# A graph kernel's output stage: loops written out, two buffers per tile, bias and relu moved to other engines

## What was changed

The loop over chunks is written out in full on every engine. The W_o1 product alternates between PSUM banks 0 and 1, the W_o2 product between banks 2 and 3, and the softplus parts alternate between two buffers each. relu(z) is now a fourth activation of ScalarE, written in place in PSUM; VectorE adds the logarithm to it there. The bias b_o2 no longer is a VectorE pass: TensorE first writes it into the bank by an f32 product with `first_row` (ones in row 0, zeros elsewhere), 512 columns wide, and the four W_o2 products accumulate on it. VectorE adds the residual in place in `inv` and writes the statistics straight to their place, so both copies go. At the end VectorE also makes `shift` = -mean times factor, and normalises two tiles of each chunk; ScalarE does the other two with an Identity activation that has scale and bias. A store waits for both.

```diff
-        x_b = G[:, 3, CHUNK:2 * CHUNK]
...
-        y_b = x_b
+        abs_o, exp_o, log_o = ([G[:, 2 * k + u, c * CHUNK:(c + 1) * CHUNK] for u, c in at] for k, at in
+                               ((0, [(0, 0), (0, 1)]), (0, [(1, 0), (1, 1)]), (1, [(0, 0), (0, 1)])))
...
-                with sp.Fori(0, FULL_TILES // CT, 1) as k:
-                    sp.wait_ge(s_norm, k + 1)
-                    sp.dma_start(out[chunk(k), :].rearrange("(t p) d -> p t d", p=P),
-                                 x1[:, bass.ds(k * CT, CT), :]).then_inc(s_out, 16)
-                sp.wait_ge(s_norm, CHUNKS)
+                for k in range(FULL_TILES // CT):
+                    for half in range(2):
+                        sp.wait_ge(s_norm[half], k + 1)
+                    sp.dma_start(out[k * CHUNK:(k + 1) * CHUNK, :].rearrange("(t p) d -> p t d", p=P),
+                                 x1[:, k * CT:(k + 1) * CT, :]).then_inc(s_out, 16)
+                sp.wait_ge(s_norm[0], CHUNKS)
...
-            def out_softplus_parts(k, first=False):
+            def out_softplus_parts(k):
+                s = k % 2
                 act.wait_ge(s_o1, k + 1)
-                act.activation(m_b, PX[:, 0, :], ACT.Abs, bias=bo1_col[:, 0:1]).then_inc(s_oa, 1)
-                act.wait_ge(s_oa, 3 * k + 1)
-                act.activation(t_b, m_b, ACT.Exp, scale=-1.0).then_inc(s_oa, 1)
-                act.wait_ge(s_oa, 3 * k + 2)
-                if not first:
-                    act.wait_ge(s_osp, k)
-                act.activation(xres, t_b, ACT.Ln, bias=1.0).then_inc(s_oa, 1)
-
-            out_softplus_parts(0, first=True)
-            with act.Fori(1, CHUNKS, 1) as k:
+                act.activation(abs_o[s], PX[:, s, :], ACT.Abs, bias=bo1_col[:, 0:1]).then_inc(s_oabs, 1)
+                act.wait_ge(s_oabs, k + 1)
+                act.activation(exp_o[s], abs_o[s], ACT.Exp, scale=-1.0).then_inc(s_oexp, 1)
+                act.activation(PX[:, s, :], PX[:, s, :], ACT.Relu, bias=bo1_col[:, 0:1]).then_inc(s_oq, 1)
+                act.wait_ge(s_oexp, k + 1)
+                if k >= 2:
+                    act.wait_ge(s_osp, k - 1)
+                act.activation(log_o[s], exp_o[s], ACT.Ln, bias=1.0).then_inc(s_oln, 1)
+
+            for k in range(CHUNKS):
                 out_softplus_parts(k)
             act.wait_ge(s_var, 2)
             act.activation(std[:, :], veps[:, :], ACT.Sqrt).then_inc(s_std, 1)
+            act.wait_ge(s_shift, 1)
+            for k in range(FULL_TILES // CT):
+                for t in range(CT // 2, CT):
+                    last = act.activation(x1[:, k * CT + t, :], x1[:, k * CT + t, :], ACT.Identity,
+                                          bias=shift[:, k * CT + t:k * CT + t + 1],
+                                          scale=rstd[:, k * CT + t:k * CT + t + 1])
+                last.then_inc(s_norm[1], 1)
...
             def out_hidden(k):
-                pe.matmul(PX[:, 0, :], wo1[:, :], agg[:, 0, chunk(k)], start=True, stop=True).then_inc(s_o1, 1)
-
-            def out_product(k, first=False):
+                if k >= 2:
+                    pe.wait_ge(s_osp, k - 1)
+                pe.matmul(PX[:, k % 2, :], wo1[:, :], agg[:, 0, k * CHUNK:(k + 1) * CHUNK],
+                          start=True, stop=True).then_inc(s_o1, 1)
+
+            def out_product(k):
+                if k >= 2:
+                    pe.wait_ge(s_oy, k - 1)
+                bank = PX[:, 2 + k % 2, :]
+                pe.matmul(node_rows(bank), first_row[:, :], bo2_bc[:, :].unsqueeze(1).to_broadcast([P, CT, D]),
+                          start=True, stop=True, skip_group_check=True)
                 pe.wait_ge(s_osp, k + 1)
-                if not first:
-                    pe.wait_ge(s_oy, k)
                 for t in range(CT):
-                    mm = pe.matmul(PX[:, 3, t * D:(t + 1) * D], sp_b[:, 0, t * P:(t + 1) * P], wo2[:, :],
-                                   start=True, stop=True)
+                    mm = pe.matmul(bank[:, t * D:(t + 1) * D], sp_b[:, k % 2, t * P:(t + 1) * P], wo2[:, :],
+                                   start=False, stop=True, skip_group_check=True)
                 mm.then_inc(s_o2, 1)
 
             out_hidden(0)
-            pe.wait_ge(s_oa, 1)
-            pe.wait_ge(s_ot, 1)
             out_hidden(1)
-            out_product(0, first=True)
-            with pe.Fori(1, CHUNKS - 1, 1) as k:
-                pe.wait_ge(s_oa, 3 * k + 1)
-                pe.wait_ge(s_ot, k + 1)
-                out_hidden(k + 1)
+            for k in range(CHUNKS):
                 out_product(k)
-            out_product(CHUNKS - 1)
+                if k + 2 < CHUNKS:
+                    out_hidden(k + 2)
...
-            def statistics(k):
-
-
-                for t in range(CT):
-                    last = dve.bn_stats(st4[:, t, :], y_b[:, t * D:(t + 1) * D])
-                last.then_inc(s_bn, 1)
-                dve.wait_ge(s_bn, 2 * k + 1)
-                dve.tensor_copy(stats[:, bass.ds(k * CT, CT), :], st4[:, :, :])
-                dve.tensor_copy(inv[:, chunk(k)], y_b).then_inc(s_bn, 1)
-                dve.wait_ge(s_bn, 2 * k + 2)
...
-            def out_softplus(k, first=False):
-                if not first:
-                    dve.wait_ge(s_osp, k)
-                dve.wait_ge(s_oa, 3 * k + 1)
-                dve.tensor_scalar(r_b, PX[:, 0, :], bo1_col[:, 0:1], 0.0, ALU.add, ALU.max).then_inc(s_ot, 1)
-                dve.wait_ge(s_ot, k + 1)
-                dve.wait_ge(s_oa, 3 * k + 3)
-                if not first:
-                    dve.wait_ge(s_o2, k)
-                dve.scalar_tensor_tensor(out=sp_b[:, 0, :], in0=r_b, scalar=-LOG2, in1=xres,
+            def out_softplus(k):
+                s = k % 2
+                dve.wait_ge(s_oq, k + 1)
+                dve.wait_ge(s_oln, k + 1)
+                if k >= 2:
+                    dve.wait_ge(s_o2, k - 1)
+                dve.scalar_tensor_tensor(out=sp_b[:, s, :], in0=PX[:, s, :], scalar=-LOG2, in1=log_o[s],
                                          op0=ALU.add, op1=ALU.add).then_inc(s_osp, 1)
 
             def out_rows(k):
                 dve.wait_ge(s_o2, k + 1)
-                yk = y_b.rearrange("p (t d) -> p t d", d=D)
-                dve.tensor_tensor(out=y_b, in0=inv[:, chunk(k)], in1=PX[:, 3, :], op=ALU.add).then_inc(s_oy, 1)
+                y = inv[:, k * CHUNK:(k + 1) * CHUNK]
+                dve.tensor_tensor(out=y, in0=y, in1=PX[:, 2 + k % 2, :], op=ALU.add).then_inc(s_oy, 1)
                 dve.wait_ge(s_oy, k + 1)
-                dve.tensor_tensor(out=yk, in0=yk, in1=bo2_bc[:, :].unsqueeze(1).to_broadcast([P, CT, D]),
-                                  op=ALU.add).then_inc(s_y2, 1)
-                dve.wait_ge(s_y2, k + 1)
-                statistics(k)
-
-            out_softplus(0, first=True)
-            with dve.Fori(1, CHUNKS, 1) as k:
+                for t in range(CT):
+                    last = dve.bn_stats(stats[:, k * CT + t, :], x1[:, k * CT + t, :])
+                last.then_inc(s_bn, 1)
+
+            out_softplus(0)
+            for k in range(1, CHUNKS):
                 out_softplus(k)
                 out_rows(k - 1)
             out_rows(CHUNKS - 1)
+            dve.wait_ge(s_bn, CHUNKS)
             inverse_std(1)
-            with dve.Fori(0, FULL_TILES // CT, 1) as k:
-                normalise(k, CT).then_inc(s_norm, 1)
-            normalise(FULL_TILES // CT, 1).then_inc(s_norm, 1)
+            dve.scalar_tensor_tensor(out=shift[:, :], in0=mean[:, :], scalar=-1.0, in1=rstd[:, :],
+                                     op0=ALU.mult, op1=ALU.mult).then_inc(s_shift, 1)
+            for k in range(FULL_TILES // CT):
+                normalise(k, CT // 2).then_inc(s_norm[0], 1)
+            normalise(FULL_TILES // CT, 1).then_inc(s_norm[0], 1)
```

More of the change, by code:

```diff
@@ L160, in build @@
         rstd = sb("rstd", [P, CHUNKS * CT])
+        shift = sb("shift", [P, CHUNKS * CT])
         x1 = inv[:, :].rearrange("p (t d) -> p t d", d=D)
@@ L390, in build @@
         s_o1 = sem("o1_ready")
-        s_oa = sem("o_act_step")
+        s_oabs, s_oexp, s_oq, s_oln = (sem(f"o_{n}_ready") for n in ("abs", "exp", "relu", "log"))
         s_osp = sem("o_softplus")
@@ L394, in build @@
         s_oy = sem("residual_added")
-        s_y2 = sem("y2_ready")
-        s_norm = sem("rows_normed")
+        s_shift = sem("shifts_ready")
+        s_norm = [sem(f"rows_normed{i}") for i in range(2)]
         s_out = sem("rows_out")
```

## The program it belongs to

```python
def ssp(t):
    return jax.nn.softplus(t) - LOG2
agg = jax.ops.segment_sum(x_ij, idx_i, num_segments=n_atoms)       # (6250, 128)
out = ssp(agg @ W_o1 + b_o1) @ W_o2 + b_o2
...
x = _layernorm(x + out, axis=-1)
```

## The kernel as it stood

| | us |
|---|---|
| median of 3 runs (lowest, highest) | 4712.81 (4708.33, 4713.27) |
| the profiled execution: time, span | 4714.74, 4713.0 |
| output stage: first W_o1 product, `inverse_std` begins, normalising begins (from the span's start) | 4621.41, 4689.85, 4693.57 |
| VectorE, PE, ScalarE busy in 4628 to 4683 (55 us) | 45.22, 34.13, 22.18 |
| one chunk: the four statistics (L1779) in the timeline; the softplus sum (L2028) and the Exp activation (L965), mean | 0.87; 0.692, 0.630 |
| the last store is issued at | 4709.30 |

### One profiled run, no edit

How to read it: one execution, slowest core, us unless ns; L and a number is a source line. 1 busy time by engine, 2 the same in 40 slices (tenths; PEclk the granted TensorE clock), 3 DMA queues, 4 the chain that set the end, 5 groups by cost and what they waited for, 6 DMA issues and landing times.

```text
span 4713.0 us, 99308 instructions
## 1 busy us (share of the span) xinstructions
PE 3467.7 (74%) x23379; PEld 2916.6 (62%) x23379; DVE 2854.4 (61%) x7761; ACT 1583.0 (34%) x2582; POOL 3266.3 (69%) x3415
## 2 busy tenths in 40 slices
PE   6666777777677777777667667677589888888874
PEld 4666666676566666666556666666455566666663
DVE  5676665555456666666445544545544577777777
ACT  3222322222222332223222222222265555556502
POOL 6766777777577777777577777777467777777700
PEclk8878888878788888888888888888855799999997
DMA  7766777777577777777455555555333566667661
GB/s 256 166 162 166 180 184 181 185 174 182 131 176 183 184 184 183 183 182 179 134 147 145 146 147 147 146 146 147 110 90 93 140 170 167 171 164 175 165 164 54
DMA packets 730468, 752.60 MB, mean 160 GB/s; under 512 B 123684, under 2 KB 631997, under 8 KB 730259
## 3 DMA queue, kind: packets, MB, share of 16 engines
q0 software_dynamic: 146432, 382.32, 30.0%
q1 hardware_dynamic: 474066, 315.98, 28.2%
q10 hardware_dynamic: 109888, 53.39, 4.0%
HBM read 584.33 MB, written 166.98 MB: 159 GB/s over the span
## 4 chain that ended last, share of the span: by engine, by line
POOL 27%; issue 25%; DMA 15%; DVE 12%; PE 11%; DVEq 4%; SPq 3%; ACT 2%; POOLq 0%; ACTq 0%
POOL G L703 22%; DMA G<-B_table,idx 6%; DMA A_table<-node_w 5%; POOL sorted_messages L706 5%; DMA sorted_messages<-G,idx 3%; PE PO L1014 3%; PE PX L1209 2%; PE PX L1261 1%; DVE M L1975 1%; PE PT L1272 1%; DVE M L1640 1%; DVE hotT L1603 1%; SPq L478 1%; DVEq L1982 1%; DVEq L1616 1%
## 5 line engine op out<-in xcount | busy, mean ns | idle before, releaser
L703 POOL DMA_INDIRECT G<-B_table,idx x2496 | 2391.0, 958 | 872.1 <-issue 730.4
L1014 PE MATMUL PO<-hot,M 128*128 128x126 f32 x9984 | 1516.1, 315 | 398.4 <-ACT M L831 395.0
L1014 PEld LDWEIGHTS PO<-hot,M 128*128 128x128 f32 x9984 | 1431.3, 228 | 481.2 <-ACT M L831 419.0
L1640 DVE TENSOR_TENSOR M<-PX,G 128x1024 f32<-128x1024 f32 x624 | 763.4, 1223 | 747.6 <-DMA G<-B_table,idx 581.0
L831 ACT ACTIVATE M<-M 128x1024 f32<-128x1024 f32 x624 | 659.7, 1057 | 1567.8 <-DVE M L1640 1540.7
L706 POOL DMA_INDIRECT sorted_messages<-G,idx x832 | 809.0, 972 | 271.3 <-issue 210.9
L1034 PE MATMUL PX<-A,hotT 126*128 126x256 bf16 x2496 | 421.7, 296 | 229.5 <-DVE M L1640 204.8
L1272 PE MATMUL PT<-M,hT 128*128 128x128 f32 x2496 | 366.3, 293 | 104.8 <-DVE agg L1991 71.1
L1034 PEld LDWEIGHTS PX<-A,hotT 126*128 126x128 bf16 x2496 | 250.2, 106 | 309.1 <-issue 173.4
L1272 PEld LDWEIGHTS PT<-M,hT 128*128 128x128 f32 x2496 | 315.9, 199 | 153.1 <-issue 71.4
L1622 DVE TENSOR_TENSOR agg<-agg,PO 128x84 f32 (+1 forms) x624 | 158.8, 254 | 273.6 <-issue 160.7
(11 more groups left out here) (210 smaller groups left out, 3727.5 us busy)
## 6 DMA issues: line engine op xcount, KB each, us to landing
rel<-relative_targets SPq DMA_DIRECT2D x834, 126.0 KB
hT<-sorted_messages SPq DMA_DIRECT2D x312, 258.0 KB
sorted_messages<-inv ACTq DMA_DIRECT2D x404, 129.0 KB
G<-B_table,idx POOLq DMA_INDIRECT x2496
A<-A_table SPq DMA_DIRECT2D x624, 63.0 KB
A_table<-node_w SPq DMA_DIRECT2D x98, 192.0 KB, 4.1
sorted_messages<-G,idx POOLq DMA_INDIRECT x832
B_table<-node_w SPq DMA_DIRECT2D x98, 128.0 KB, 4.1
```

Of the source, the lines that this page charges most:

```text
L703: pool.indirect_dma_start(out=G[:, u, j * H:(j + 1) * H], out_offset=None, in_=B_d[l][:, :], in_offset=at).then_inc(s_G[u], 16)
L1014: mm = pe.matmul(PO[:, s, h * WIN3:(h + 1) * WIN3].rearrange("p (r w) -> p r w", r=3), M[:, s, j * H + h * P:j * H + (h + 1) * P], hot[:, ...
L1640: dve.tensor_tensor(out=M[:, u % 2, :], in0=PX[:, 0:2, :].rearrange("p b f -> p (b f)"), in1=G[:, u, :], op=ALU.add).then_inc(s_add, 1)
```

## Forecast, written ahead of the run

ScalarE and a chain over two rounds were to bound the output stage's rounds; 25 us saved there plus 3 at normalising and stores, less 1 for gaps, gave 4686 us, 80% range 4680 to 4701.

## Timing with the edit

The kernel now needs 0.69% less time.

| | before | after |
|---|---|---|
| median us (lowest, highest) | 4711.43 (4708.33, 4713.27), 4 runs | 4679.74 (4676.53, 4684.96), 4 runs |
| span of the profiled execution | 4713.0 | 4682.0 |
| first W_o1 product starts | 4621.41 | 4623.43 |
| 13 chunks, to the first line of `inverse_std` | 68.44 | 39.69 |
| factors, to the first normalised tile | 3.72 | 3.50 |

The ratio after to before is 0.9931, with a 95% interval from 0.9918 to 0.9943: 31.7 us faster. (With a fourth execution, the median of the kernel before is 4711.43 us and no longer 4712.81.) The two traces add up: 28.75 + 0.22 + 4.05 = 33.0 us gained from the first W_o1 product on, less 2.0 us by which that product started later, is the 31.0 us between the spans.

The account below looks back on a forecast made before the run.

Parts of the forecast that it names:

- VectorE and the single buffers set the round of 5.02 us: Output stage before the change: VectorE and single buffers bound each round, 5.02 us from relu to relu, 13 rounds 68.4 us.
- ScalarE and the chain of two rounds set rounds of 2.95 us: Output stage after: ScalarE (2.75 us) and a 5.7 us two-round chain set 2.95 us rounds, 12 taking 35.4 us.
- the first softplus: Start of the output stage after the change: about 4.6 us until the first softplus.
- the last rows: End of the output stage's rounds after the change: 3.5 us for the last rows, within 43.5 us.
- the normalising and stores: End of the kernel: normalising is halved but the stores then bind; 3 us saved against 19.4 us before.
- the 1 us set aside for gaps: Whole saving: 1 us taken off the 28 us sum for gaps.
- the prediction's own parts for the tail: Normalising and stores: 10.5 us of pure transfer plus some 5 us for first tiles, start and landing.
- The strongest way to no gain is the clock: Output-stage rounds: at granted clock 0.50 TensorE sets 5.2 us or more, about 4712 us; 4722 with gaps; alternating, 4698.

## Review

### Why the direction was right and the forecast saving too small

**The main cause.** The output stage became 33.0 us shorter between the two traces. Taken first, writing the loops out gives 12.0 of these (8.9 in the chunks, 2.8 at the stores, 0.3 at the factors): with only that done to the old kernel it took 4691.63 us, against 4705.88 on the same chip. Most of the rest, 19.0 us in the chunks, comes from VectorE's lighter work together with the second buffers. With the buffers doubled and VectorE's passes left in place, a round was 4.29 us with VectorE busy for 19.21 of 20 us, the same as with the loops written out alone. With the passes moved and one buffer each, it was 4.44; with both it is 2.69 on average. The last 2 us are 1.3 at the stores, from the second engine that normalises, and 0.9 in the chunks, which the second buffers gave with VectorE's passes left in place, mostly at the start. Two things stay open: the loops were not put back into the changed kernel, so their share is what they cost in the old one; and one buffer each was run only with the relu in place in PSUM, which holds the bank until the sum (with the relu elsewhere, an estimate from that trace is 3.1 us a round).

**"VectorE and the single buffers set the round of 5.02 us."** Part of the story. Of it, 0.72 us was idle time of VectorE that belonged to the loop: 0.45 at its end and the rest at waits inside. The larger part was visible as 0.48 us of idle time after VectorE's own instruction, and the prediction gave it no term. Since the prediction built the new round from its parts, this did not spoil the sum, but it left out what gave 12.0 of the 33.0 us.

**"ScalarE and the chain of two rounds set rounds of 2.95 us."** This is the step that failed, for the chain only by its size. The chain of sum, W_o2 product, W_o1 product and four activations was estimated at 5.7 us for two rounds by adding up whole durations (two products of 1.12, 2.75 for the activations, 0.69 for the sum), and the 2.85 us a round were then raised to 2.95. It measures 5.34 from sum to sum. The four activations take 2.44 us from the first start to the last end and not 2.75: their durations are 2.58 together, and their records overlap. The two products take 2.06 and not 2.24, and two short waits add 0.15. Twelve rounds took 32.3 us and not 35.4. That the chain sets the round was shown: leaving out the bias product (TensorE's product that writes b_o2 into the bank) left the round at 2.70 us, and moving the W_o1 product ahead of the W_o2 product cut it to 2.61, or 2.34 without the bias product. It does so by a hair, since TensorE's three products alone need 2.61, and TensorE was busy for 19.87 of 20 us. ScalarE, which the prediction named beside the chain, does not: it set the round only at 2.34, with the other two limits out of its way.

**The smaller terms** erred to the same side: the first softplus 4.4 us and not 4.6, the last rows 3.0 and not 3.5, the factors 0.2 less, the normalising and stores 4.05 us saved and not 3, and the 1 us set aside for gaps was not needed. The stores do bind, as predicted: the transfer engines are busy for 0.99 of the time at 286 GB/s, and the prediction's own parts for the tail, 10.5 and 5 us, come to 15.5 where 15.38 was measured; it counted 3 us saved where they gave 3.9. Of the 4.05 us, 2.8 come from the loops and 1.3 from the two engines, so the second engine at the normalising is the least of the parts. Adding 3.1, 0.2, 0.5, 0.2, 1.0 and 1.0 gives 6.0, the gap between the 27 us forecast and the 33.0 that the traces show. All allowances leaned the same way. That the median then lay 0.3 us under the range and not inside it is chance: single executions of the changed kernel lie between 4676.5 and 4685.0 us.

**"The strongest way to no gain is the clock."** It did not come: the granted clock is 1.00 through the rounds, with TensorE busy for 19.87 of 20 us. In the kernel before it swung, with a W_o1 product of 1.12 us in one round and 2.07 in another. With the bias product left out the clock was 1.00 in the steady rounds too, but it fell to 0.50 for about 3 us near the start, after TensorE had waited 2.48 us for the first sum, and one round took 3.70 us. The same fall, after the same wait, shows with the bias product left out and the W_o1 product moved. With the bias product in that gap the wait was 1.62 us and the clock stayed at 1.00, in either order of the products. So the added product may have helped the clock at the start; with one trace of each kernel this is not shown. The prediction's argument against this rival, that the new order leaves TensorE few gaps, is what the rounds show.

### What to carry to other kernels

Where an engine's idle time follows its own instruction inside a loop, write the loop out before moving any work: here that alone gave 12 of 33 us. Before taking work off the busiest engine or doubling buffers, work out the round that the other limit leaves: here either alone left it at 4.29 and 4.44 us, and both together gave 2.69. For the new round, take the chain from the start of its first record to the start of the same record when the chain comes round again, as adding up durations counts overlaps twice, and then look at the order of the instructions on each engine of that chain: one product moved ahead of another took the round from 2.7 to 2.6 us here.

### What was not expected of the hardware

The loops cost 0.72 us a round of idle time on VectorE (5.01 us a round in the loop, 4.29 written out; all engines' loops were written out at once, so how much is its own loop's was not parted). The Trainium skill's page "Advanced Engine Details and Errata", section "Control Flow Timing", gives about 108 ns for a compare-and-branch and 51 ns for a branch; these traces show 0.48 us instead of 0.03 at the loop's end, more than the two together, and 0.19 us instead of 0.04 at a wait for the instruction before. Which instructions of the loop take the rest was not tested.

A busy TensorE is not always granted the full clock: in the filter stage, at 3500 us of the kernel before, it was busy for 18.66 of 20 us and was granted 0.50, the lower of its two levels, while the output stage was granted 1.00 at 19.87 of 20 after the change, and also at 13.74 of 20 with one buffer each. The Trainium skill's page "TensorE: Matmul & The Clock Gate", Part 1, says that activity releases the throttle; the output stage after the change agrees, the filter stage does not, and what differs between the two was left open.

In the eighth chunk VectorE started the sum 0.48 us after its last input, the logarithm (L973), had ended, and 0.82 us after its own instruction before, with nothing to wait for that the trace shows; in the other chunks of this kernel it started 0.08 to 0.11 us after the logarithm. Timeline of the kernel after:

```profile
4645.02 0.62 ACT L973 ACTIVATE G<-G 128x512 f32<-128x512 f32 x1
...
4646.12 0.69 DVE L2025 SCALAR_TENSOR_TENSOR agg<-PX,G 128x512 f32<-128x512 f32 x1 [0.82 <-issue]
```

The eighth sum is 0.48 or 0.49 us late in the four other kernels with the relu on ScalarE too (one buffer each, no bias product, and the W_o1 product moved with and without it), so this is no accident of one execution. What it is stayed open.
